# Experts in two waves: a mixture-of-experts kernel that starts its first tiles while the last batch is still being scattered

## The chip, the cores and the metric

One Trainium2 chip, one core of it. The metric is the time of one execution on the device in microseconds (us).

## The reference

Two layers over x of 4 batches x 1024 tokens x 256 numbers. The first mixes channels: attention between the columns of a batch, not between its tokens. The second sends each token to 4 of 16 experts.

```python
def attn(x):                       # x: (4, 1024, 256)
    q, k, v = x @ Wq, x @ Wk, x @ Wv
    scores = einsum('bes,bfs->bef', q.T, k.T) / sqrt(8)      # 256 x 256 for a batch
    return (softmax(scores) @ v.T).T @ Wo

def ffn(x):
    t = x * rsqrt(mean(x * x) + 1e-5) * norm_w
    logits = t @ gate_w.T + gate_b                           # 4096 x 16
    vals, idx = top_k(logits, 4)
    G = zeros.at[..., idx].set(softmax(vals))
    h = einsum('mh,eoh->emo', t, w1) + b1
    a, b = minimum(h[..., ::2], 7), clip(h[..., 1::2], -7, 7)
    y = einsum('emi,edi->emd', a * sigmoid(1.702 * a) * (b + 1), w2) + b2
    return x + einsum('me,emd->md', G, y)

x = x + layernorm(attn(layernorm(x)))
x = x + layernorm(ffn(layernorm(x)))
```

## The kernel before

The program is written out by hand: each engine has its own list of instructions, and semaphores tie the lists together. It has three stages.

**Front**, once per batch (`front(i, side)` on each engine; batches 1 and 2 in a loop, 0 and 3 beside it). A batch is 8 tiles of 128 tokens. For batch i the engines add the attention, norm, compute the gate's logits, choose four experts for each token (`choose`), the gates (`gates_of`) and the place of each choice in its expert's list (`places_of`). The list of expert e is a region of `rows`, a tensor in the chip's HBM named expert_rows; a row holds a token's normed values in two float16 parts and its number and gates. `stage_rows` (DVE) and `high_rows` (ScalarE) put together the rows of tile j in the buffer `stage[:, j]`; POOL then sends them with four indirect DMAs (`scatter`, L507), one per choice. Tiles 0 and 1 of a batch are scattered in its own front, tiles 2 to 7 in the next one's; for the last batch those follow the front. Also within the fronts, TensorE turns the weights of four experts per batch (`turn_weights`, L934), and ScalarE and DVE split them into two float16 parts that stay in the tile `W` (`high_weights` L650, `low_weights` L1234). The weights come through SP's queue (`load_expert`, L362 and L364).

**Tables**, once all four batches are counted. An expert's list is cut into tiles of 256 rows, and a step computes one tile. There are 79 steps, which is enough for any choice of experts; ones that are not needed take a region of empty rows at the end. TensorE and DVE compute for each step its first row (`step_row`), its expert (`step_mark`, `step_at`) and its biases (`step_biases`), from the counts, between DVE's last stagings. SP writes 256 empty rows behind each expert's list (L384, a loop of 17), since its last tile is seldom full; then it loads b2 eight times (L388), waits for the tables, the paddings and all scatters, and only then loads tiles.

**Experts**, steps 0 to 78 in rounds of 8 (`RING`). For each, SP (`load_tile`) reads two numbers of the tables into registers, waits for `h_done` of the step four earlier (`DATA` = 4 tile buffers), issues a transposing DMA of the tile (L405), the load of its marks (L409; token numbers and gates), and at each fourth step the biases (L414). TensorE does 24 matmuls for h (`first`, L996) and, two steps later, 12 for y (`second`, L1009). DVE clips and multiplies (L1365, L1381, L1385, L1373), ScalarE takes the sigmoid, the high part and the gate's factor (L735, L596, L745). POOL adds each half of the results to the tokens' rows of result_sums in HBM with an indirect DMA that accumulates (`send`, L553); a bounds check drops the empty rows. Four result buffers (`RESULTS`); a write waits for that of two steps earlier, into the same sums.

**Ends**, per batch: the sums are loaded, b2 is added through TensorE, and the second norm and the last addition follow. They wait for every result. POOL computes the scales for it (`ffn_scales`, L497 and L499, before the experts) and DVE splits b2 into three bfloat16 parts (L1346 to L1354, before step 0).

On SP the order is as it stands in the program: weights, paddings, b2, tiles. The same holds for every engine. So what sets the start of the experts is a few lines of SP:

```python
sp.wait_ge(tables_ready, 1)
sp.wait_ge(step_biases_ready, 1)
sp.wait_ge(pads_written, 16 * (E + 1))
for j in range(TB):
    sp.wait_ge(rows_sent[j], 16 * TOP * B)
```

Of the kernel before, what the change touches and what calls it, by code (L numbers as in the profile page):

```python
# [14 lines left out]
P = 128  # L15
# [3 lines left out]
TOP = 4  # L19
# [34 lines left out]
def moe_block(nc, x, wq, wk, wv, wo, norm_w, gate_w, gate_b, w1, b1, w2, b2, out):  # L54
# [13 lines left out]

    FIRST, SECOND = 0, 2
# [18 lines left out]
    with ExitStack() as ctx:  # L88
# [26 lines left out]
        zero_rows = sb("zero_rows", [P, ROW])  # L115
        step_at = sb("step_at", [1, SPAN], I32)
        step_row = sb("step_row", [1, SPAN], I32)
        step_mark = sb("step_mark", [1, SPAN], I32)
        pad_row = sb("pad_row", [1, E + 1], I32)
# [35 lines left out]
        tile_i = sb("tile_i", [E, 1], I32)  # L155
        tiles = sb("tiles", [E, 1], BF16)
        tiles_less = sb("tiles_less", [E, 1], BF16)
        tiles_to = sb("tiles_to", [E, 2])
        step_no = sb("step_no", [E, SPAN])
        pad_f = sb("pad_f", [1, E + 1])  # L160
        pad_base = sb("pad_base", [1, E + 1])
# [13 lines left out]
        passed, here, step_f = (xnT[0:n, m * SPAN:(m + 1) * SPAN] for m, n in enumerate((E, E, 1)))  # L175
        passed = passed.bitcast(BF16)[:, 0:SPAN]
# [33 lines left out]
        bias_raw, bias_rows = (raw1[0:E, 1].rearrange("p c n -> p (c n)")[:, i * O:(i + 1) * O] for i in range(2))  # L210
# [10 lines left out]
        pads_written = sem("pads_written")  # L221
        tile_loaded = [sem(f"tile_loaded{i}") for i in range(DATA)]
# [52 lines left out]
        passed_ready = sem("passed_ready")  # L275
        unit_biases_ready = sem("unit_biases_ready")
        steps_done = sem("steps_done")
        step_biases_done = sem("step_biases_done")
        step_biases_ready = sem("step_biases_ready")
# [30 lines left out]
        counts_row, counts_col, tiles_ahead = bank[5][0:1, 0:E], bank[5][0:E, E:E + 1], bank[5][0:E, E + 1:E + 2]  # L310
        step_expert, step_skip = bank[5][0:1, P:P + SPAN], bank[5][0:1, 2 * P:2 * P + SPAN]
# [24 lines left out]
        def _(sp):  # L336
# [32 lines left out]
            sp.wait_ge(zeros_ready, 1)  # L369
# [12 lines left out]
            with sp.Fori(0, E + 1) as e:  # L382
                at = sp.value_load(pad_row[0:1, bass.ds(e, 1)], min_val=0, max_val=ROW_MAX)
                sp.dma_start(rows[bass.ds(at, T), :].rearrange("(p n) d -> p n d", n=2),  # L384
                             zero_rows[:].unsqueeze(1).to_broadcast([P, 2, ROW])).then_inc(pads_written, 16)

            for n in range(P // E):
                sp.dma_start(b2_f[n * E:(n + 1) * E, :], b2).then_inc(b2_loaded, 16)  # L388

            sp.wait_ge(tables_ready, 1)  # L390
            sp.wait_ge(step_biases_ready, 1)
            sp.wait_ge(pads_written, 16 * (E + 1))
            for j in range(TB):
                sp.wait_ge(rows_sent[j], 16 * TOP * B)
# [21 lines left out]

            for c in range(RING):
                load_tile(0, c)
            with sp.Fori(1, ROUNDS - 1) as m:
# [42 lines left out]
        def _(pool):  # L462
# [16 lines left out]
            pool.memset(of_no_token[:, :, 1], 0.0).then_inc(consts, 1)  # L479
            pool.iota(of_no_token[:, :, 0].bitcast(I32), pattern=[[0, E]], base=N,  # L480
                      channel_multiplier=0).then_inc(consts, 1)
            pool.iota(step_no[:], pattern=[[1, SPAN]], base=0, channel_multiplier=0,
                      allow_small_or_imprecise_dtypes=True).then_inc(consts, 1)
            pool.iota(pad_base[:], pattern=[[REGION, E + 1]], base=0, channel_multiplier=0,
# [8 lines left out]
            def ffn_scales(b):  # L493


                at = slice(b * TB, (b + 1) * TB)
# [3 lines left out]
                                   ALU.mult).then_inc(ffn_scales_ready, 1)  # L500

            def scatter(b, side, j):
# [3 lines left out]
                for k in range(TOP):  # L506
                    pool.indirect_dma_start(  # L507
                        rows, bass.IndirectOffsetOnAxis(ap=row_i[:, side, j * TOP + k:j * TOP + k + 1], axis=0),
                        stage[:, j, :], None).then_inc(rows_sent[j], 16)

            def front(i, side, next_batch=True, last_batch=True):
# [13 lines left out]
                for j in range(2):  # L525
                    scatter(i, side, j)
# [13 lines left out]
            pool.wait_ge(step_biases_done, 1)  # L540
            pool.memset(gate_quarters[:, :, 3, 1, :], 0.0).then_inc(gate_parts_zeroed, 1)

            def send(m, c):
# [6 lines left out]
                for h in range(2):  # L550
                    pool.wait_ge(y_ready, 2 * (m * RING + c) + h + 1)
                    apart(pool)
                    pool.indirect_dma_start(  # L553
                        sums[c % 2], bass.IndirectOffsetOnAxis(ap=marks[:, c, h, 0:1].bitcast(U32), axis=0),
                        y_t[:, c % RESULTS, h, :], None, bounds_check=last_token, oob_is_err=False,
                        compute_op=ALU.add).then_inc(result_sent[c], 16)


            last_token = pool.to_reg(N - 1)
# [920 lines left out]
```

## Time and profile before

| | us |
|---|---|
| median of 3 runs | 667.31 (665.02 to 674.26) |
| the profiled execution | 667.96 |
| its span, first to last instruction | 666.2 |
| mean granted clock of TensorE | 0.885 |
| busy: TensorE / VectorE / ScalarE / POOL | 529.1 / 480.2 / 313.4 / 449.2 |
| step 0 of the experts begins | 282.44 |

PE is TensorE, DVE VectorE, ACT ScalarE, POOL GpSimd, SPq the DMA queue of SyncE. "L996" is line 996 of the kernel. "[36.16 <-DMA ...]" in a timeline is the idle time ahead of the instruction and what ended it. "issue" is time in which an engine waited for nothing that the profile shows. A granted clock of 1.00 is 2.4 GHz, 0.50 is 1.2 GHz. The share of DMA is the mean busy share of the core's 16 DMA engines. SP's register loads are not shown in its timeline: they are the time between its rows.

### The profile page before, as it was taken

Reading aid. Unit: us, or ns where it says so; the run is one execution under the profiler, and the core shown is the slowest. Engines: PE = TensorE matmul, PEld = TensorE weight load, DVE = VectorE, ACT = ScalarE, POOL = GpSimd, SP = SyncE. Lnnn points to the kernel's source line nnn. Section 1 sums busy time; section 2 is a strip of 40 time slices with the busy share of each in tenths; the row PEclk is TensorE's granted clock in tenths of the full one; section 3 lists DMA queues with packets and bytes.
Section 4 is the critical chain, followed back from the end, with each engine's and each line's share of the span. In section 5 each row is a group of like instructions: output and inputs, shape, how many; then the busy total and the mean of one; then the engine's idle time right before and its main releaser. Section 6 shows DMA issues by size and latency. Waiting matters only on the chain.

```text
span 666.2 us, 15525 instructions
## 1 busy us (share of the span) xinstructions
PE 529.1 (79%) x3923; PEld 454.7 (68%) x3924; DVE 480.2 (72%) x1286; ACT 313.4 (47%) x665; POOL 449.2 (67%) x364
## 2 busy tenths in 40 slices
PE   0889789689774540099999999999999999983973
PEld 0777667567663520088888888888888888872752
DVE  5236847947835660179989999999999999983675
ACT  1146346436345240035555555555555555554662
POOL 2001268768677677828878888888888878885773
PEclk9999779969766555589999999999999999996997
DMA  6991163453463357549998899998999899903783
GB/s 223 316 370 56 53 196 136 142 197 128 145 193 124 123 196 289 162 87 127 129 120 130 119 136 138 127 128 130 124 134 128 122 131 127 129 4 94 262 260 141
DMA packets 167524, 101.20 MB, mean 152 GB/s; under 512 B 118944, under 2 KB 153136, under 8 KB 167488
## 3 DMA queue, kind: packets, MB, share of 16 engines
q1 hardware_dynamic: 138592, 65.06, 41.1%
q0 software_dynamic: 28896, 35.70, 28.0%
q8 instruction: 17, 0.28, 0.2%
q14 instruction: 19, 0.16, 0.1%
HBM read 26.57 MB, written 57.18 MB: 126 GB/s over the span
## 4 chain that ended last, share of the span: by engine, by line
PE 55%; DVE 10%; SPq 9%; DMA 8%; issue 7%; POOL 7%; ACT 3%; DVEq 0%; ACTq 0%; POOLq 0%
PE bank L996 25%; PE bank L1009 13%; PE bank L874 5%; POOL expert_rows L507 5%; DMA W<-result_sums 4%; SPq L405 3%; PE bank L831 3%; PE bank L840 2%; PE bank L895 2%; DVE W L1234 2%; DMA raw<-in_L_ffn_w 2%; PE bank L934 2%; SPq L409 1%; SPq L401 1%; SPq L400 1%
## 5 line engine op out<-in xcount | busy, mean ns | idle before, releaser
L553 POOL DMA_INDIRECT result_sums<-area,marks x158 | 258.7, 1637 | 65.1 <-issue 29.2
L996 PE MATMUL bank<-area,W 128*128 128x256 f16 x1896 | 221.9, 274 | 37.2 <-DMA area<-expert_rows 37.2
L996 PEld LDWEIGHTS bank<-area,W 128*128 x1896 | 186.1, 98 | 60.9 <-issue 38.1
L507 POOL DMA_INDIRECT expert_rows<-stage,row_i x128 | 126.2, 986 | 59.1 <-issue 35.2
L1365 DVE TENSOR_SCALAR area<-bank,bias_ring 128x256 f32<-128x256 f32 x316 | 137.8, 477 | 18.5 <-PE bank L996 9.6
L1009 PE MATMUL bank<-W,area 128*128 x948 | 116.4, 273 | 1.3 <-ACT area L745 1.3
L1009 PEld LDWEIGHTS bank<-W,area 128*128 128x128 f16 x948 | 92.6, 98 | 12.6 <-issue 1.9
L745 ACT ACTIVATE area<-bank,marks 128x256 f32<-128x256 f32 x158 | 74.2, 473 | 43.3 <-PE bank L1009 41.3
L596 ACT ACTIVATE area<-area 128x512 f16<-128x512 f32 x79 | 49.8, 630 | 72.1 <-DVE area L1385 70.5
L735 ACT ACTIVATE area<-area 128x512 f32<-128x512 f32 x79 | 49.8, 630 | 61.9 <-DVE area L1365 61.2
L490 POOL TENSOR_TENSOR rstd_both<-var_eps,pow_half 128x8 f32<-128x8 f32 (+1 forms) x21 | 31.1, 1483 | 70.1 <-DVE var_eps L1105 60.3
L934 PE MATMUL bank<-ident,raw 128*128 128x128 f32 x192 | 40.2, 369 | 28.2 <-DVE W L1234 18.0
L1385 DVE SCALAR_TENSOR_TENSOR area<-area 128x512 f32<-128x512 f32 x79 | 54.7, 692 | 8.2
L1381 DVE SCALAR_TENSOR_TENSOR area<-area 128x512 f32<-128x512 f32 x79 | 54.7, 692 | 2.7
L934 PEld LDWEIGHTS bank<-ident,raw 128*128 128x128 f32 x192 | 30.9, 191 | 35.5 <-DVE W L1234 18.5
L1373 DVE TENSOR_TENSOR area<-area 128x512 f16<-128x512 f32 x79 | 53.9, 682 | 0.7 <-ACT area L596 0.7
L596 ACT ACTIVATE area<-bank 128x512 f32<-128x512 f32 x48 | 27.1, 597 | 51.7 <-PE bank L831 20.3
L650 ACT ACTIVATE W<-bank,norm_scaled 128x512 f16<-128x512 f32 x32 | 21.6, 688 | 31.6 <-PE bank L934 31.6
L576 POOL TENSOR_TENSOR W<-W 128x256 f32<-128x256 f32 x32 | 23.4, 756 | 15.4 <-DMA W<-result_sums 15.3
L874 PE MATMUL bank<-area 128*128 128x256 f32 x128 | 33.2, 425 | 0.0
L840 PE MATMUL bank<-area 128*128 128x256 f32 x128 | 30.4, 398 | 3.5 <-DVE area L1124 3.5
L874 PEld LDWEIGHTS bank<-area 128*128 128x128 f32 x128 | 27.7, 220 | 4.6
(157 smaller groups left out, 588.8 us busy)
## 6 DMA issues: line engine op xcount, KB each, us to landing
raw<-in_L_ffn_w SPq DMA_DIRECT2D x32, 256.0 KB, 3.4
result_sums<-zero_rows SPq DMA_DIRECT2D x2, 4096.0 KB, 21.2
W<-result_sums SPq DMA_DIRECT2D x32, 256.0 KB, 4.7
expert_rows<-zero_rows SPq DMA_DIRECT2D x17, 288.0 KB, 2.6
X<-in_L_attn_x SPq DMA_DIRECT2D x8, 512.0 KB, 5.2
raw<-in_L_ffn_w SPq DMA_DIRECT2D x32, 128.0 KB, 3.6
out<-W SPq DMA_DIRECT2D x8, 512.0 KB, 3.8
result_sums<-area,marks POOLq DMA_INDIRECT x158
```

What stands on the lines that cost most here:

```text
L507: pool.indirect_dma_start(rows, bass.IndirectOffsetOnAxis(ap=row_i[:, side, j * TOP + k:j * TOP + k + 1], axis=0), stage[:, j, :], None).t ...
L553: pool.indirect_dma_start(sums[c % 2], bass.IndirectOffsetOnAxis(ap=marks[:, c, h, 0:1].bitcast(U32), axis=0), y_t[:, c % RESULTS, h, :], ...
L596: return act.activation(to, of, ACT.Copy)
L745: act.activation(y_t[:, c % RESULTS, h, :], bank[4 + h][:, 0:D], ACT.Copy, scale=marks[:, c % RING, h, 1:2]).then_inc(y_ready, 1)
L874: last = pe.matmul(halves(j // 2)[j % 2], xnT[:, c, j * P:(j + 1) * P], mixer[:, c, :], start=(c == 0), stop=(c == C - 1))
L934: last = pe.transpose(to[:, c * D + q * P:c * D + (q + 1) * P], of, ident[:, :])
L996: last = pe.matmul(to, of, uT2[:, c % DATA, 2 * u_part + h, :], start=(n == 1), stop=(n == 3 * C))
L1009: last = pe.matmul(to, act_hl[:, c % 2, C * a_part + h, t * P:(t + 1) * P], W[:, bass.ds(at + (2 * W1PART + w_part * W2PART + h * D), D)], ...
L1365: last = dve.tensor_scalar(to[:, r, i * T:(i + 1) * T], h[:, i * T:(i + 1) * T], bias_ring[:, slot, C * k + i:C * k + i + 1], most * H_SCA ...
L1373: dve.tensor_tensor(act_hl[:, c % 2, C:2 * C].rearrange("p k t -> p (k t)"), b_t[:, c % 2, :], act_hl[:, c % 2, 0:C].rearrange("p k t -> p ...
L1381: dve.scalar_tensor_tensor(out=b_t[:, r, :], in0=b_t[:, r, :], scalar=(1.0 - LIMIT) * H_SCALE, in1=a_t[:, r, :], op0=ALU.max, op1=ALU.mult ...
L1385: dve.scalar_tensor_tensor(out=b_t[:, r, :], in0=b_t[:, r, :], scalar=A_SCALE / H_SCALE ** 2, in1=sig_t[:, r, :], op0=ALU.mult, op1=ALU.mu ...
```

## The change

The steps are dealt out twice. **Wave one** has 32 steps (`EARLY`, rounds 0 to 3) over tiles that the first three batches alone fill: 12288 choices in 16 lists leave at least 33 full tiles, whatever the choices. Its tables are computed inside the front of batch 3 (`tiles_of(0)`, `here_of(0)`, `rows_of(0)` on DVE; `count_rows(0)`, `count_tiles(0)`, `spread_steps(0)` on TensorE). **Wave two** has the other 47 steps; its tables are computed with the same functions between the steps of round 0, from all counts less what wave one took.

- SP: tile 0 waits for the first tables and for the scatters of batches 0 to 2 only. The loads of b2 come behind round 0; 16 paddings come one behind each tile of rounds 1 and 2; the 17th is written early, in the front. Ahead of round 4 SP waits for the second tables, the paddings and the last batch's scatters (`last_rows_sent`). b1 is loaded early, into a tile of its own.
- POOL: of the last batch's 32 scatters, 16 are issued ahead of the first result and one behind the results of each of steps 0 to 15. Result writes of wave one have no bounds check, as their tiles are full. `ffn_scales` moves into rounds 4 to 7.
- DVE: all of batch 3's rows are staged ahead of step 0. The split of b2 (`split_b2`) moves into the last round. The biases are scaled after the spreading, by two copies from PSUM, and ScalarE's copy of `step_biases` goes.
- TensorE: six small matmuls of tables in the front of batch 3, nine in round 0.

```diff
+    EARLY_ROUNDS = 4
+    EARLY = EARLY_ROUNDS * RING
+    assert EARLY * T <= N * TOP * (B - 1) // B - E * (T - 1)
+    WAVES = (slice(0, EARLY), slice(EARLY, SPAN))
...
@@ sync
+            sp.dma_start(bias_raw[:], b1).then_inc(b1_loaded, 16)
...
+            sp.dma_start(rows[ROW_MAX:ROW_MAX + T, :].rearrange("(p n) d -> p n d", n=2),
+                         no_token).then_inc(pads_written, 16)
...
-            sp.wait_ge(w_low, 3 * E)
-            sp.dma_start(bias_raw, b1).then_inc(b1_loaded, 16)
-
-            sp.wait_ge(pad_ready, 1)
-            with sp.Fori(0, E + 1) as e:
+            def pad(e):
+
                 at = sp.value_load(pad_row[0:1, bass.ds(e, 1)], min_val=0, max_val=ROW_MAX)
                 sp.dma_start(rows[bass.ds(at, T), :].rearrange("(p n) d -> p n d", n=2),
-                             zero_rows[:].unsqueeze(1).to_broadcast([P, 2, ROW])).then_inc(pads_written, 16)
-
-            for n in range(P // E):
-                sp.dma_start(b2_f[n * E:(n + 1) * E, :], b2).then_inc(b2_loaded, 16)
-
-            sp.wait_ge(tables_ready, 1)
-            sp.wait_ge(step_biases_ready, 1)
-            sp.wait_ge(pads_written, 16 * (E + 1))
-            for j in range(TB):
-                sp.wait_ge(rows_sent[j], 16 * TOP * B)
+                             no_token).then_inc(pads_written, 16)
...
+            sp.wait_ge(tables_ready, 1)
+            for j in range(TB):
+                sp.wait_ge(rows_sent[j], 16 * TOP * (B - 1))
             for c in range(RING):
                 load_tile(0, c)
-            with sp.Fori(1, ROUNDS - 1) as m:
+
+            sp.wait_ge(w_low, 3 * E)
+            for n in range(P // E):
+                sp.dma_start(b2_f[n * E:(n + 1) * E, :], b2).then_inc(b2_loaded, 16)
+
+            sp.wait_ge(pad_ready, 1)
+            with sp.Fori(1, 1 + E // RING) as m:
+                for c in range(RING):
+                    load_tile(m, c)
+                    pad((m - 1) * RING + c)
+            for m in range(1 + E // RING, EARLY_ROUNDS):
+                for c in range(RING):
+                    load_tile(m, c)
+
+            sp.wait_ge(tables_ready, 2)
+            sp.wait_ge(pads_written, 16 * (E + 1))
+            sp.wait_ge(last_rows_sent, 16 * TOP * TB)
+            with sp.Fori(EARLY_ROUNDS, ROUNDS - 1) as m:
...
@@ gpsimd
-            for j in range(2, TB):
-                scatter(B - 1, (B - 1) % 2, j)
-            for b in range(B):
-                ffn_scales(b)
...
+                    if full:
+                        pool.indirect_dma_start(sums[c % 2], to, of, None,
+                                                compute_op=ALU.add).then_inc(result_sent[c], 16)
...
+            AHEAD = TB // 2 * TOP
+            for n in range(AHEAD):
+                scatter_last(n)
             pool.wait_ge(sums_zeroed, 32)
-            for c in range(RING):
-                send(0, c)
-            with pool.Fori(1, ROUNDS - 1) as m:
+            for m in range(EARLY_ROUNDS):
+                for c in range(RING):
+                    send(m, c, full=True)
+                    if AHEAD + m * RING + c < TB * TOP:
+                        scatter_last(AHEAD + m * RING + c)
...
+            with pool.Fori(EARLY_ROUNDS, EARLY_ROUNDS + B) as m:
                 for c in range(RING):
                     send(m, c)
+                ffn_scales(m - EARLY_ROUNDS)
...
@@ tensor
             for c in range(RING):
                 step(0, c)
-            with pe.Fori(1, ROUNDS - 1) as m:
+                if c == 1:
+                    count_rows(1)
+                elif c == 3:
+                    count_tiles(1)
+                elif c == 6:
+                    spread_steps(1)
...
@@ vector
                 choose(i, lambda: fill(7, (4, 5)))
                 gates_of(i)
+                if not next_batch:
+                    rows_of(0)
                 places_of(i, side)
...
             for c in range(RING):
                 step(0, c)
+                if c == 1:
+                    tiles_of(1)
+                elif c == 4:
+                    here_of(1)
+                elif c == 6:
+                    rows_of(1)
```

How it moves the instructions, by the compiled order of each engine. **SP, behind the last weights.** Before, a padding's loop (17 times round), b2, and the first register load of tile 0 (step_row and step_mark are the tables):

```order
L379 DMA raw<-in_L_ffn_b 16x512
L382 UNCONDITIONAL_BRANCH
L382 ISA
L383 TENSOR_LOAD pad_row
L383 ISA x2
L384 ISA
L384 DMA expert_rows<-zero_rows 256x1x288
L382 REGISTER_ALU
L382 COMPARE_AND_BRANCH
L388 DMA raw<-in_L_ffn_b 16x256 x8
L400 TENSOR_LOAD step_row
```

Now, behind the loop of the weights:

```order
L387 REGISTER_ALU
L387 COMPARE_AND_BRANCH
L402 TENSOR_LOAD step_row
L402 ISA x2
L403 TENSOR_LOAD step_mark
L403 ISA x2
L407 ISA
L407 DMA_TRANSPOSE area<-expert_rows 128x4x256
```

Tile 0 stands directly behind the weights; the paddings and b2 have moved behind it. **SP, rounds 1 and 2** of the changed kernel, from the middle of one tile to the padding that follows it:

```order
L403 TENSOR_LOAD step_mark
L403 ISA x2
L32 ISA
L407 ISA
L407 DMA_TRANSPOSE area<-expert_rows 128x4x256
L411 ISA
L411 DMA marks<-expert_rows 128x2x2
L394 ISA
L394 TENSOR_LOAD pad_row
L394 ISA x2
L395 ISA
L395 DMA expert_rows<-zero_rows 256x1x288
```

Each of the 16 tiles there has a register load and a DMA of 288 KB more behind it than before. **POOL, behind the last front.** Before (L507 scatters, L553 result writes):

```order
L507 DMA expert_rows<-stage,row_i 73984x288 x48
L497 TENSOR_TENSOR ffn_rstd<-ffn_rstd,pow_half 128x8
L499 TENSOR_TENSOR ffn_bias<-x_mean_neg,ffn_rstd 128x8
...
L541 MEMSET raw 128x32x16
L553 DMA result_sums<-area,marks 4096x256 x16
L563 UNCONDITIONAL_BRANCH
```

Now (L529 scatters, L588 result writes of wave one):

```order
L529 DMA expert_rows<-stage,row_i 73984x288 x32
L588 DMA result_sums<-area,marks 4096x256 x2
L529 DMA expert_rows<-stage,row_i 73984x288
L588 DMA result_sums<-area,marks 4096x256 x2
L529 DMA expert_rows<-stage,row_i 73984x288
L588 DMA result_sums<-area,marks 4096x256 x2
```

Of the scatters that stood in one run, 16 have moved in among the result writes, one behind each pair, and the power operations (L497) have moved behind wave one.

## Rows read from the trace of the kernel before

**Rows 1.** Windows: start:end, length, busy (instructions) of PE, PEld, DVE, ACT, POOL, PEclk, DMA, GB/s
```profile
240.00:282.00 42.00, 2.42 (x11) 1.94 (x11) 8.57 (x44) 3.73 (x8) 33.51 (x35) 0.50 0.66 232
300.00:550.00 250.00, 249.17 (x2282) 222.71 (x2281) 231.69 (x447) 139.72 (x254) 206.20 (x128) 1.00 0.93 128
```

**Rows 2.** Timeline of PE around 282 and 338 us: start, us, engine, line, what, [idle before]
```profile
282.44 10.33 PE L996 MATMUL bank<-area,W 128*128 128x256 f16 x72 [36.16 <-DMA area<-expert_rows]
...
338.49 2.81 PE L996 MATMUL bank<-area,W 128*128 128x256 f16 x24 [0.83 <-DMA area<-expert_rows]
```

**Rows 3.** SP's queue: its timeline from 242 to 406 us, and the paddings' issues (ns)
```profile
242.14 28.24 SPq L384 DMA_DIRECT2D expert_rows<-zero_rows  x17
270.59 4.06 SPq L388 DMA_DIRECT2D raw<-in_L_ffn_b  x8
278.84 1.36 SPq L405 DMA_TRANSPOSE area<-expert_rows  x1
...
280.97 0.59 SPq L414 DMA_DIRECT2D bias_ring<-step_biases  x1
282.83 1.28 SPq L405 DMA_TRANSPOSE area<-expert_rows  x1
...
302.76 1.25 SPq L405 DMA_TRANSPOSE area<-expert_rows  x1
...
328.45 1.32 SPq L405 DMA_TRANSPOSE area<-expert_rows  x1
...
332.06 1.25 SPq L405 DMA_TRANSPOSE area<-expert_rows  x1
...
339.80 1.26 SPq L405 DMA_TRANSPOSE area<-expert_rows  x1
...
405.31 1.27 SPq L405 DMA_TRANSPOSE area<-expert_rows  x1
...
L384 SPq DMA_DIRECT2D expert_rows<-zero_rows x17: 550/551/617, 242.1 to 269.8; - x17
```

**Rows 4.** Timeline of POOL: scatters (L507) and result writes (L553)
```profile
224.91 1.25 POOL L507 DMA_INDIRECT expert_rows<-stage,row_i  x1 [0.30 <-issue]
...
275.01 0.96 POOL L507 DMA_INDIRECT expert_rows<-stage,row_i  x1 [0.30 <-issue]
...
296.41 1.68 POOL L553 DMA_INDIRECT result_sums<-area,marks  x1 [12.15 <-ACT area L745]
...
304.63 1.54 POOL L553 DMA_INDIRECT result_sums<-area,marks  x1 [0.30 <-issue]
```

**Rows 5.** Timeline of DVE: the end of the gates, the last weights, tables
```profile
229.94 0.29 DVE L1195 SCALAR_TENSOR_TENSOR dense<-gate_e,gate_inv 128x128 f32<-128x128 f32 x1
...
239.72 0.69 DVE L1234 SCALAR_TENSOR_TENSOR W<-bank,W 128x512 f16<-128x512 f32 x1 [0.98 <-ACT W L650]
...
243.03 0.22 DVE L1326 TENSOR_TENSOR area<-bank,step_no 1x80 f32<-1x80 f32 x1
...
243.70 0.47 DVE L1319 TENSOR_SCALAR raw<-raw 16x256 f32<-16x256 f32 x2
```

**Rows 6.** DMA queues and issues from 400 to 450 us
```profile
q0 software_dynamic: 3744, 3.15, 50.6%
q1 hardware_dynamic: 17591, 3.43, 44.4%
...
result_sums<-area,marks POOLq DMA_INDIRECT x27
area<-expert_rows SPq DMA_TRANSPOSE x13
```

**Rows 7.** Windows of the front stages, columns as in Rows 1
```profile
120.00:125.00 5.00, 3.33 (x22) 2.44 (x20) 4.86 (x25) 1.74 (x5) 4.07 (x5) 1.00 0.30 112
125.00:130.00 5.00, 1.16 (x8) 0.84 (x8) 4.72 (x19) 1.57 (x3) 4.05 (x4) 1.00 0.61 160
130.00:135.00 5.00, 4.09 (x16) 2.86 (x16) 3.65 (x11) 2.28 (x4) 3.76 (x4) 0.52 0.59 189
```

More of the change, by code:

```diff
@@ L155, in moe_block @@
         tile_i = sb("tile_i", [E, 1], I32)
+        expert_cols = sb("expert_cols", [E, 7])
+        tile_f, taken, row_base, expert_col, row_col = (expert_cols[:, n:n + 1] for n in range(5))
+        early_to = expert_cols[:, 5:7]
         tiles = sb("tiles", [E, 1], BF16)
[L157 to L161, printed above, removed]
+        tiles_to = sb("tiles_to", [E, 2, 2])
+        step_no = sb("step_no", [E, MOST])
+        passed = sb("passed", [E, MOST])
+        here = sb("here", [E, MOST])
+        pad_base = sb("pad_base", [1, E])
         AREA = 4 * TB * D + 2 * D
@@ L524, in front @@
                     scatter(i - 1, 1 - side, 7)
-                for j in range(2):
-                    scatter(i, side, j)
+                if next_batch:
+                    for j in range(2):
+                        scatter(i, side, j)
             power(1, 1)
@@ L1029, in _ @@
                 step(0, c)
-            with pe.Fori(1, ROUNDS - 1) as m:
+                if c == 1:
[4 more added lines that the diff above has]
+                    spread_steps(1)
+            with pe.Fori(1, EARLY_ROUNDS) as m:
+                for c in range(RING):
+                    step(m, c)
+            pe.wait_ge(tables_ready, 2)
+            with pe.Fori(EARLY_ROUNDS, ROUNDS - 1) as m:
                 for c in range(RING):
@@ new lines, in rows_of @@
+            def rows_of(w):
+                at = WAVES[w]
+                n = at.stop - at.start
+                dve.wait_ge(steps_done, w + 1)
+                link(dve.scalar_tensor_tensor(out=step_row[:, at], in0=step_shift[w][:, 0:n], scalar=float(LAST),
+                                              in1=step_no[0:1, 0:n], op0=ALU.add, op1=ALU.add))
+                dve.tensor_scalar(step_row[:, at], step_row[:, at], float(LAST), float(T), ALU.min, ALU.mult)
+                dve.tensor_scalar(step_mark[:, at], step_expert[w][:, 0:n], 2.0, None, ALU.mult)
+                dve.tensor_scalar(step_at[:, at], step_expert[w][:, 0:n], float(WE), None, ALU.mult)
+                for k, (op0, by, op1, then) in enumerate(((ALU.mult, H_SCALE, ALU.bypass, None),
+                                                          (ALU.add, 1.0, ALU.mult, H_SCALE))):
+                    last = dve.tensor_scalar(step_biases[:, at, C * k:C * (k + 1)].rearrange("p s k -> p k s"),
+                                             unit_biases[w][:, C * k:C * (k + 1), 0:n], by, then, op0, op1)
+                last.then_inc(tables_ready, 1)
@@ L1256, in front @@
                 gates_of(i)
+                if not next_batch:
+                    rows_of(0)
                 places_of(i, side)
@@ L1348, in _ @@
[L1348 to L1354 removed]
+            for j in range(2, TB):
+                stage_rows(B - 1, (B - 1) % 2, j)
+            dve.wait_ge(staged, TB * B)
```

217 lines of the change are left out of this document (115 added, 102 removed).

## The prediction

> **What bounds the kernel now.** I read the page's forty slices first: they show one hole in TensorE, from about 240 us on, in the middle of a kernel that is otherwise dense. The windows put numbers to it [rows 1]: in the 42 us from 240 to 282 TensorE is busy 2.42 us at a granted clock of 0.50 (the 1.2 GHz level), while from 300 to 550 it is busy 249.17 of 250 us at 1.00 (2.4 GHz). So there are two regimes: a gap of 40 us, and an expert stage in which TensorE sets the pace. One step is 36 matmuls, and 2282 in 250 us are 63.4 steps, 3.94 us each.
>
> The timeline of TensorE says what ended the gap [rows 2]: step 0 begins at 282.44 us, after 36.16 us of waiting for the transposed tile. That tile is the last link of a chain. POOL's scatters of the last batch end at 275.97, landing 2.5 us later, and SP lets the first tile go only then [rows 3, 4]. SP itself was busy until 270.4 with 17 paddings, and until 274.7 with the eight loads of b2 [rows 3]. DVE had its last piece of expert weights ready at 240.41 [rows 5]. Everything that TensorE needs, other than rows of tokens, is there 42 us before it starts.
>
> The third reading is SP's own pace in the stage, since the change puts the paddings there [rows 3]. At first, tiles 0 to 7 are issued from 278.84 to 302.76, 3.42 us each. Then it is slower: tiles 7 to 13, 302.76 to 328.45, 4.28 each. From tile 16 (339.80) to tile 33 (405.31) it is 3.85 each. TensorE wants one per 3.94, so SP has 0.1 us of slack per step, and at step 14 TensorE did wait 0.83 us for a tile [rows 2]. SP is the second bound, close behind TensorE.
>
> **The start.** In the changed order the SP queue has nothing between the last weight load and tile 0 but two waits: for the first tables, and for the scatters of three batches. The third batch's last scatter ends at 226.16 [rows 4]. The tables come from DVE behind the gates, whose last instruction ends at 230.23 [rows 5]. The new table code adds, behind that, four operations like those at 243.03 (0.22 us) and two bias copies like the pair at 243.70 (0.47 us) [rows 5]: with their gaps 1.5 us. The two earlier parts (tile counts, the marks of each step) lie where DVE waits for ScalarE or for the logits, so I cost them at nothing; without that cover they would be some ten operations of 0.22, 2 us. First tables at 231.7, then 1.27 us for two register loads (from 281.56 to 282.83, [rows 3]): tile 0 goes at 233.0. TensorE's start is then set by the weights: 240.41 + 1.5 = 241.9, say 242.0, where it was 282.44. Gross gain **40.4 us**. The first steps run at the low clock in both kernels.
>
> **What SP does in wave one.** Tiles 0 to 7 at 3.42 us: 233.0 + 27.4 = 260.4. Then the b2 loads, 4.06 us: 264.4. Then tiles 8 to 23, each with a padding. A padding was 28.24 / 17 = 1.66 us in a loop of its own; its issue alone is 0.55, and one register load is half of 1.27, together 1.19 [rows 3]. Unrolled among the tiles it is between these; I take 1.35. A tile is 3.85 (the same queue beside full traffic), so a pair is 5.2 us. Both ends for the range: 3.42 + 1.19 = 4.6, and 4.28 + 1.66 = 5.9. It can't cost less than nothing, since every padding is an issue and a load more and nothing is taken out of a tile's.
>
> Tile 24 is issued at 264.4 + 16 x 5.2 = 347.6. A tile was used 3.6 us after its issue began in quiet (278.84 to 282.44) and 6.4 us in traffic (332.06 to 338.49) [rows 2, 3]; in traffic is nearest: step 24 starts at **354.0**. Before, step 14 started at 338.49, so step 24 at 338.49 + 10 x 3.94 = 377.9. The gain left is **23.9 us**. Unhindered, step 24 would have started at 377.9 - 40.4 - 0.8 = 336.7, and the rest of 17.3 us is waiting for tiles, in small pieces of 1.2 us per step, from about step 14 to step 24. With the ends of the range: 264.4 + 73.6 + 3.6 = 341.6, a gain of 36.3; and 264.4 + 94.4 + 6.4 = 365.2, a gain of 12.7.
>
> After tile 24 SP issues at 3.85 again and TensorE at 3.94: the debt is not paid back, and does not grow.
>
> **What lies beside it, at no cost.** The second set of tables costs TensorE nine small matmuls in round 0, and DVE some fifteen operations of about 0.22 us, 3.5 us. DVE is busy 231.69 of 250 us in the stage [rows 1], 0.29 us free per step. That would delay TensorE by some 2.5 us, but step 24 waits for its tile all the same: the delay is swallowed by the wait. If SP's stall goes, these 2.5 us are late next. At the border of the waves SP waits for the last scatters and paddings: the paddings end with tile 23, and the scatters with step 15's results, so it is met before tile 32 is due.
>
> **POOL.** A scatter costs 0.96 + 0.30 us and a result write 1.54 + 0.30 [rows 4], so steps 0 to 15, with two writes and one scatter, ask for 4.94 us of POOL. The first write comes 14.0 us after step 0 starts (282.44 to 296.41): at 256. The sixteen steps end on POOL at 335, where TensorE alone would want 319. Four result buffers give back some 7 us, so POOL would hold TensorE for 9 us by step 16. That is time in which SP's tiles come nearer, and it ends before SP's 17.3: the two are not added. A write without a bounds check is in no row; it lies between a scatter's 0.96 and 1.54, and I take 1.54, the nearer operation. At 0.96 POOL asks 3.8 and the point falls away. Queued behind POOL's writes is nothing but more writes.
>
> **The tail.** Four power pairs move into rounds 4 to 7, 2.1 us of POOL in a round that has 8 x 0.25 free; the split of b2 moves into DVE's last steps, four pieces of 0.75 us against 0.29 free. I take **+1.0 us**, between 0 and 3.
>
> **The sum.** It is made against the profiled execution, 667.96 us (span 666.2 and 1.76 around it); the median of three is 667.31, so they stand within 0.1%. 667.96 - 23.9 + 1.0 = **645.1 us**.
>
> **Rivals.** *SP keeps up* (18%): a pair costs 4.6 or less, the DMA queue has less to do than before at that point, and TensorE hardly waits. Then 667.96 - 40.4 + 2.5 + 1.0 = 631 us, or 633 by the lower end above. Against it: SP had only 0.1 us per step to spare.
>
> *The 16 DMA engines saturate* (20%). From 400 to 450 the hardware queue takes 44.4% for 13 tiles, 1.71 us each, and the software queue 50.6% for 27 writes, 0.94 each [rows 6]: a step asks 3.6 of 3.94 us. From 240 to 282 the engines are busy 0.66 x 42 = 27.7 us for 232 GB/s x 42 = 9.7 MB, so a padding (0.29 MB) is 0.83 us and a scatter (0.15 MB) 0.42 [rows 1]. Round 1 then asks 3.6 + 0.83 + 0.42 = 4.85 us per step, and round 2 4.4, under SP's 5.2. But when the engines were full, SP needed 4.28 per tile; then a pair costs 5.9, and the time is 667.96 - 12.7 + 1.0 = 656 us.
> The Trainium skill (DMA: Bandwidth & Descriptors, "Issuing engines are not separate DMA queues") says that transfers begun by different engines end on the same 16 DMA engines and interleave there, so spreading them saves only sequencer time. The trace agrees in that the two queues' shares add up to 95%. By that rule alone wave one could not go below 4.85 us per step in round 1 and 4.4 in round 2: tile 24 at 264.4 + 38.8 + 35.2, used 6.4 later, and 636 us in all; it is SP's sequencer that makes it more.
>
> *Slower: TensorE's clock falls in wave one* (5%). With 3.94 us of work in 5.2, TensorE is busy 76% of rounds 1 and 2. Rows of the front stages [rows 7]: busy 3.33 of 5 us kept 1.00; busy 1.16 of 5 was followed by 0.52. A step at the low level lasts 7.9 us instead of 5.2, 2.7 more. Nine such steps eat the gain; if it held for all of rounds 1 and 2 and the start of 3 (18 steps) the kernel would take 645 + 49 = 694 us. For it speaks only that the waits recur in every step.
>
> *No gain, because the start does not move* (1%): SP's waits could be met late. The order shows nothing ahead of tile 0 that ends after 232.
>
> **The numbers.** Forecast 56% (time 637 to 652), SP keeps up 18%, DMA engines 20%, clock 5%, start 1%. A measurement of this kernel can tell about 2% from no change, that is below 654 or above 681. The forecast and the first rival lie below 654, and two fifths of the second: 0.82 faster. The rest of that rival and the last one give 0.13 same, the clock 0.05 slower. Predicted 645; the range 631 to 658 runs from the first rival to a little beyond the second's 656.
>
> **What would show it.** In the changed profile: the first expert matmul at about 242; transposes 3.4 us apart in round 0 and 5.2 in rounds 1 and 2; TensorE waiting for tiles 15 us or more in all between steps 10 and 24, and hardly before and after; POOL's scatters gone from the gap; a clock of 1.00 from about 252 on. It is wrong if TensorE waits for ScalarE or POOL there instead, if transposes are closer than 4.6 us with no waits, or if step 24 starts outside 342 to 365.

## The result: 0.7% slower

| | before | changed |
|---|---|---|
| median of 20 runs, us | 667.2 (662.4 to 674.3) | 672.6 (667.0 to 678.6) |
| profiled execution, us (span) | 667.96 (666.2) | 671.23 (669.5) |
| step 0 begins | 282.44 | 242.44 |
| step 24 begins | 377.9 | 367.41 |
| the last result write ends | 608.06 | 612.67 |

The ratio is 1.0069, with a 95% interval of 1.0042 to 1.0095: slower, by less than a measurement with few runs could tell. It leaves out the one execution of each kernel that lay more than 1.5% above its fastest, and compares means. 645 was forecast. The start came 40.0 us earlier, as forecast; 29.5 of those were gone by step 24, and by the last result write the kernel was 4.6 us behind.

The page of the changed kernel, its shares and four lines of its slices:

```profile
PE 538.5 (80%) x3939; PEld 455.8 (68%) x3940; DVE 481.3 (72%) x1301; ACT 308.1 (46%) x664; POOL 457.9 (68%) x366
...
PE   0889789689774679878667999999999899961974
...
POOL 2001268768667668888886688888788788885764
PEclk9999779869766569989899999999999999995898
DMA  6992153454353458999998999777777797812794
```

The hole in PE is gone. In its place PE has many slices of 6 to 8 where it had 9: first from 250 to 370 us, and again behind 500.

Its windows (start:end, length, busy of PE, PEld, DVE, ACT, POOL, PEclk, DMA share, GB/s), which answer to [rows 1]:

```profile
250.00:300.00 50.00, 43.79 (x380) 37.21 (x379) 40.68 (x92) 21.62 (x42) 41.16 (x30) 0.97 0.93 165
300.00:350.00 50.00, 37.61 (x319) 30.93 (x317) 32.80 (x63) 19.76 (x36) 41.47 (x29) 0.97 0.98 172
350.00:400.00 50.00, 44.90 (x407) 39.49 (x408) 40.60 (x79) 24.44 (x45) 36.10 (x23) 1.00 0.96 140
400.00:450.00 50.00, 50.00 (x461) 44.81 (x459) 46.38 (x91) 28.26 (x51) 41.63 (x28) 1.00 0.85 121
...
550.00:600.00 50.00, 42.73 (x382) 36.05 (x380) 44.52 (x99) 22.54 (x46) 41.56 (x26) 1.00 0.66 91
```

Read POOL's column: 41.2 to 42.0 us of 50 in every window but one (41.95 and 41.82 in the two left out), whether PE is busy 37.61 or 50.00. That is no 83% of an engine with room: between two indirect DMAs of POOL there are 0.30 us even when the next one waits for nothing [rows 4], so 25 DMAs in 50 us take 7.5 more. POOL's queue has next to no gap in these windows. Only from 350 to 400 does it have some 7 us free: 36.10 busy, and 0.30 for each of 23.

PE's timeline, steps 0, 8, 10, 16 and 24 (compare [rows 2]):

```profile
242.44 7.30 PE L1053 MATMUL bank<-area,W 128*128 128x256 f16 x48 [2.59 <-DMA area<-expert_rows]
...
277.14 2.79 PE L1053 MATMUL bank<-area,W 128*128 128x256 f16 x24 [1.80 <-DMA area<-expert_rows]
...
289.75 4.42 PE L1053 MATMUL bank<-area,W 128*128 128x256 f16 x24 [3.58 <-DMA area<-expert_rows]
...
321.91 4.21 PE L1053 MATMUL bank<-area,W 128*128 128x256 f16 x24 [3.48 <-DMA area<-expert_rows]
...
367.41 2.79 PE L1053 MATMUL bank<-area,W 128*128 128x256 f16 x24 [1.58 <-DMA area<-expert_rows]
```

From step 8 on nearly each step waits for its tile. SP's timeline says why: tile 8, tiles 14 and 15 with the padding between them, and tiles 24 and 32, the two ends of round 3 (compare [rows 3]):

```profile
270.97 1.46 SPq L407 DMA_TRANSPOSE area<-expert_rows  x1
...
305.53 1.30 SPq L407 DMA_TRANSPOSE area<-expert_rows  x1
307.10 0.39 SPq L411 DMA_DIRECT2D marks<-expert_rows  x1
308.35 0.59 SPq L395 DMA_DIRECT2D expert_rows<-zero_rows  x1
310.74 1.28 SPq L407 DMA_TRANSPOSE area<-expert_rows  x1
...
363.05 1.32 SPq L407 DMA_TRANSPOSE area<-expert_rows  x1
...
391.35 1.25 SPq L407 DMA_TRANSPOSE area<-expert_rows  x1
```

Tiles 8 to 24 take (363.05 - 270.97) / 16 = 5.76 us each, tiles 24 to 32 without paddings 3.54. A padding costs SP's queue 2.2 us: 0.60 of issue, 1.01 for its register load ahead of it, and a gap to the next tile of 1.95 where tiles without a padding have 1.48 (means of 16 and of 8). The pair shown is a short one, 5.21; the sixteen run from 5.16 to 6.47. In this stretch SP waited 0.6 us in all for other engines, and never for a result, so the time is its own.

In wave two the waits are of another kind. The longest of them from 480 to 620 us (who waited for what: us in total, times, longest), and POOL's timeline around one scale pair and at its last write:

```profile
ACT area L787 <- DMA result_sums<-area,marks: 40.9, 22, 4.9
```

```profile
443.11 1.76 POOL L591 DMA_INDIRECT result_sums<-area,marks  x1 [0.30 <-issue]
444.32 2.28 POOL L523 TENSOR_TENSOR ffn_rstd<-ffn_rstd,pow_half 128x8 f32 x1
446.77 0.68 POOL L525 TENSOR_TENSOR ffn_bias<-x_mean_neg,ffn_rstd  x1 [0.17 <-POOL ffn_rstd L523]
448.06 1.62 POOL L591 DMA_INDIRECT result_sums<-area,marks  x1 [0.61 <-issue]
...
611.12 1.55 POOL L591 DMA_INDIRECT result_sums<-area,marks  x1 [0.30 <-issue]
```

ScalarE can't scale a result, since the result buffer of four steps earlier has not been written out. Before, it never waited for that in the stage. SP waits as well: a tile's marks go into a buffer that the results of eight steps earlier must have left, and from 400 to 610 us SP stood 20.6 us for that, in 15 waits, where in the kernel before it stood 4.1, in 6. And a scale pair holds the writes from 444.87 to 448.06, 3.2 us; four of them are 12.8.

So a second theory stood beside the forecast's own. **Theory S**: only SP's queue took the gain. **Theory Q**: POOL's queue is the floor of the whole stretch. Before, it held 158 writes in 311.65 us (296.41 to 608.06), 1.97 each with its gap, as much as half a step of TensorE (3.94 / 2). That equality alone proves nothing, since TensorE feeds POOL; what counts is how little of it is waiting: the writes are 258.7 us and the 0.30 between them 47, so 5 to 6 us were free in 311. And in TensorE's gap POOL was not waiting but working, on scatters and scale pairs: it stood still for 12.15 us only, ahead of its first write [rows 4]. An early start of TensorE gives POOL those 12 us and what was free in the stage, and no more.

Added up from POOL's timelines, in us, the stretch from its first result write to the end of its last:

| | first write | last ends | writes (158) | scatters | other work | between them |
|---|---|---|---|---|---|---|
| before | 296.41 | 608.06 | 258.7 | 0 | 0 | 53.0 |
| changed | 257.98 | 612.67 | 263.7 | 17.3 | 12.2 | 61.5 |

The first write came 38.4 us earlier. The stretch behind it grew by 43.0: 17.3 for 16 scatters, 12.2 for four scale pairs and a small job, 5.0 of longer writes, and 8.5 between them, of which 6 are waiting.

### The profile page after: what moved, and what is told of

It reads as the page before. It is cut to its first block, busy times and chain, and to the rows that moved or that the text cites. A ratio compares the mean times of both kernels' runs of the same rounds, so it can differ in the third digit from the quotient of the medians.

```text
span 669.5 us, 15439 instructions
## 1 busy us (share of the span) xinstructions
PE 538.5 (80%) x3939; PEld 455.8 (68%) x3940; DVE 481.3 (72%) x1301; ACT 308.1 (46%) x664; POOL 457.9 (68%) x366
## 4 chain that ended last, share of the span: by engine, by line
PE 38%; SPq 15%; issue 13%; DMA 12%; DVE 10%; POOL 7%; ACT 3%; POOLq 0%; DVEq 0%; ACTq 0%
PE bank L1053 14%; PE bank L1066 6%; POOL result_sums L591 5%; DMA result_sums<-area,marks 5%; PE bank L916 5%; SPq L407 4%; PE bank L873 3%; PE bank L882 2%; PE bank L937 2%; SPq L403 2%; DMA area<-expert_rows 2%; DMA raw<-in_L_ffn_w 2%; SPq L402 2%; DMA W<-result_sums 2%; PE bank L976 2%
## 5 line engine op out<-in xcount | busy, mean ns | idle before, releaser
L1053 PE MATMUL bank<-area,W 128*128 128x256 f16 x1896 | 224.9, 276 | 29.0 <-DMA area<-expert_rows 28.6
L591 POOL DMA_INDIRECT result_sums<-area,marks x94 | 157.0, 1670 | 31.9 <-issue 25.5
L529 POOL DMA_INDIRECT expert_rows<-stage,row_i x128 | 128.5, 1004 | 60.9 <-issue 33.6
L588 POOL DMA_INDIRECT result_sums<-area,marks x64 | 106.7, 1667 | 27.1 <-issue 13.5
L787 ACT ACTIVATE area<-bank,marks 128x256 f32<-128x256 f32 x158 | 71.7, 472 | 71.5 <-DMA result_sums<-area,marks 40.9
L1126 PE MATMUL bank<-W,ident 128*128 128x256 f32 x64 | 21.8, 426 | 13.3 <-POOL W L622 13.3
(162 smaller groups left out, 628.4 us busy)
## 6 DMA issues: line engine op xcount, KB each, us to landing
result_sums<-zero_rows SPq DMA_DIRECT2D x2, 4096.0 KB, 20.6
```

The source lines that it names most:

```text
L529: pool.indirect_dma_start(rows, bass.IndirectOffsetOnAxis(ap=row_i[:, side, j * TOP + k:j * TOP + k + 1], axis=0), stage[:, j, :], None).t ...
L588: pool.indirect_dma_start(sums[c % 2], to, of, None, compute_op=ALU.add).then_inc(result_sent[c], 16)
L591: pool.indirect_dma_start(sums[c % 2], to, of, None, bounds_check=last_token, oob_is_err=False, compute_op=ALU.add).then_inc(result_sent[c ...
L787: act.activation(y_t[:, c % RESULTS, h, :], bank[4 + h][:, 0:D], ACT.Copy, scale=marks[:, c % RING, h, 1:2]).then_inc(y_ready, 1)
L1053: last = pe.matmul(to, of, uT2[:, c % DATA, 2 * u_part + h, :], start=(n == 1), stop=(n == 3 * C))
```

## The experiments

Each was timed beside the kernel before, on one of three chips, so ratios are the better comparison across chips. The kernel before took 665.0 us on that of runs 1 to 4, 666.7 on that of runs 5, 6, 7 and 9, and 665.4 on that of runs 8, 10 and 11.

**1. Scale pairs into wave one.**

```diff
+            SCALES_AT = (20, 22, 24, 26)
...
                         scatter_last(AHEAD + m * RING + c)
+                    if m * RING + c in SCALES_AT:
+                        ffn_scales(SCALES_AT.index(m * RING + c))
...
-                ffn_scales(m - EARLY_ROUNDS)
```

> The changed kernel, but POOL computes the four scale pairs behind steps 20, 22, 24 and 26, where it waited for ScalarE (some 8 us between 350 and 380 us), not in rounds 4 to 7, where each costs 3.2 us between two result writes. Theory Q (POOL's queue, gapless in wave two, sets the end): the last result write ends 8 to 12 us earlier, about 661 to 665 us in all. Theory S (only SP's queue in wave one cost the gain, the rest is TensorE's own pace): no more than 3 us less, 670 or above.

Measured: 662.2 us, ratio 0.997 (0.994 to 1.001). The last write ends at 601.8, 10.9 us earlier than in the change, with step 24 at 367.54 as there. For Q, whose 661 to 665 it meets, while S wanted 670 or more. The size is less sure than it looks. Of the 10.9 us in the two traces, 6.0 are writes that took less in all (257.7 us against 263.7), and two executions of one and the same kernel (runs 9 and 10) differ by 6.8 in that. By the ratios, 0.997 against 1.0069, the edit is worth 1.0%, some 6 us.

**2. Paddings from ScalarE's queue.**

```diff
@@ sync, rounds 1 and 2
                     load_tile(m, c)
-                    pad((m - 1) * RING + c)
@@ scalar, behind the steps of rounds 1 and 2
+                at = act.value_load(pad_row[0:1, bass.ds(e, 1)], min_val=0, max_val=ROW_MAX)
+                act.dma_start(rows[bass.ds(at, T), :].rearrange("(p n) d -> p n d", n=2),
+                              zero_rows[:].unsqueeze(1).to_broadcast([P, 2, ROW])).then_inc(pads_written, 16)
```

> The changed kernel, but the 16 paddings of rounds 1 and 2 are issued by ScalarE (same bytes, same rounds), so that SP's queue has only tiles. Theory S: tiles are 3.8 us apart in rounds 1 and 2, step 24 starts at 343 to 348 us where it was 367, and the whole gains those 20 us: about 652. Theory Q: step 24 starts earlier as well, but POOL has only its own idle time to give back, some 8 to 10 us, so the kernel takes 662 to 665 and ScalarE waits for result writes from wave one on. Theory D (the 16 DMA engines, busy 0.98 there, set the pace of rounds 1 and 2): step 24 stays at 360 or later.

Measured: 668.6 us, ratio 1.003 (1.0005 to 1.006). Step 24 starts at 358.1, not at 343 to 348: 9 us of the 20. And the longest waits from 250 to 400 us are no longer for tiles (the last line is SP's own):

```profile
ACT area L779 <- DMA result_sums<-area,marks: 34.3, 16, 5.6
...
PE bank L1056 <- DMA area<-expert_rows: 5.4, 6, 1.4
...
SPq L405 <- DMA result_sums<-area,marks: 17.1, 12, 4.8
```

S falls. Q's mechanism is seen: ScalarE waits for writes in wave one already, and so does SP, which in the change waited for none up to 400 us. Its 17.1 us of waiting for POOL's results, 10.3 of them between tiles 8 and 24, hold back the tiles, which come 4.70 us apart from tile 8 to tile 24, and not 3.8, though the paddings are gone. But Q's number is missed too: the time is above its 662 to 665, and POOL's last write ends at 613.1, no earlier than in the change. For D, the 16 DMA engines, step 24 had to stay at 360 or later, and it came at 358.1, which is close. Their share rose to 1.07 from 300 to 350 us, so this run alone doesn't exclude them; runs 6 and 8 do better.

**3. Both.** The two edits together.

> Both edits together: paddings from ScalarE, scale pairs behind steps 20 to 26. Theory S: TensorE runs at its pace from 242 us on, about 636 us. Theory Q: POOL's work behind its first result write is 158 writes at 1.97 us, 16 scatters at 1.3 and 12.8 of scales, 345 us from 257, so the last write ends at about 602 and the kernel takes 658 to 661, no better than the two edits' smaller gain suggests.

Measured: 661.8 us, ratio 0.995 (0.992 to 0.998); the last write ends at 603.9. TensorE's step 24 starts at 353.8, 14 us earlier than in run 1, and the time is the same as there within the intervals. Both numbers lie about 1 to 2 us above Q's (602, and 658 to 661) and far from S's 636. Fourteen microseconds of earlier steps have nowhere to go but into POOL's backlog: it had 1.1 us of idle time left behind its first write, over and above the 0.30 of each gap, against 6.5 in run 1.

**4. The kernel before, with its scale pairs moved late.** One part of the change alone.

```diff
-            for b in range(B):
-                ffn_scales(b)
...
+            with pool.Fori(4, 4 + B) as m:
+                for c in range(RING):
+                    send(m, c)
+                ffn_scales(m - 4)
```

> The kernel before with one part of the change alone: the four scale pairs move from the gap ahead of the experts into rounds 4 to 7. Theory Q (POOL has no slack in the stage, a write costs 1.97 us with its gap, as much as TensorE's half step): 9 to 13 us slower, 676 to 680. My term in the prediction (0.25 us free per step, 8 steps a round): 0 to 3 us slower, 667 to 670.

Measured: 680.0 us, ratio 1.023 (1.019 to 1.028), 15 us slower, a little more than Q's 9 to 13. The trace has both halves of it, the pair (2.9 to 3.8 us between two writes here, where 0.3 is usual) and the wait that it causes from 400 to 620 us, which the kernel before doesn't have:

```profile
451.07 2.71 POOL L497 TENSOR_TENSOR ffn_rstd<-ffn_rstd,pow_half 128x8 f32 x1
453.95 0.20 POOL L499 TENSOR_TENSOR ffn_bias<-x_mean_neg,ffn_rstd  x1 [0.17 <-POOL ffn_rstd L497]
455.38 1.61 POOL L551 DMA_INDIRECT result_sums<-area,marks  x1 [1.22 <-ACT area L750]
```

```profile
ACT area L750 <- DMA result_sums<-area,marks: 36.3, 16, 4.6
```

No byte was moved by this edit, only POOL's time. The four holes are 3.76 (451.62 to 455.38), 3.73, 3.73 and 2.87 us, 12.9 more than four usual gaps, and the last write ends 12.8 us later than in the kernel before (620.87): all of it arrives at the end.

**5 to 8. Half of POOL's writes left out.** In these only the first half of each tile's results is added to the sums. That takes POOL off the floor, and shows what is under it. It takes the bytes of those writes away too, so a difference between a full and a half kernel is not POOL's alone; the half kernels are compared with each other.

```diff
-                for h in range(2):
-                    pool.wait_ge(y_ready, 2 * (m * RING + c) + h + 1)
+                for h in range(1):
+                    pool.wait_ge(y_ready, 2 * (m * RING + c) + 2)
```

(and 16 for 32 in the waits for result_sent). The kernel before, the change, the change with the edits of runs 2 and 1, and the change with run 2's alone:

> The kernel before, but POOL writes only the first half of each step's results (79 writes where there were 158; the second half of each tile is left out of the sums). It is the base for the next two. Theory Q and theory S agree: in the kernel before TensorE sets the pace from 282 us on, so only the tail behind the last step gets shorter, 3 to 6 us: 660 to 664.

> The changed kernel with the same half of the writes left out, which takes some 150 us of POOL's work out of the stage. Theory Q: with POOL no longer the floor, the two waves bring what SP's queue leaves of the early start: step 24 at 350 to 362 us, no loss behind it, and 15 to 27 us less than half_before: 635 to 648. Rival (the gain was lost to something else than POOL in wave two): within 5 us of half_before.

> Half of the writes left out, paddings from ScalarE, scale pairs behind steps 20 to 26. Theory Q: neither SP nor POOL holds TensorE now, so nearly the whole early start of 40 us is kept: 30 to 38 us less than half_before, 624 to 633. Rival (the 16 DMA engines or the added table work keep it): 640 or more.

> The changed kernel with half of the result writes left out and the paddings issued by ScalarE; the scale pairs stay in rounds 4 to 7. Against the run with the paddings on SP (653.2) it has SP's queue alone relieved. If SP's pairs at 5.7 us are what held step 24 at 371 there: step 24 at 340 to 346 and 627 to 632 in all, the same as with the scale pairs moved too, since POOL has time for them. If the scale pairs cost anything by themselves with POOL half empty: 634 or more.

| half of the writes | us | ratio to before (interval) | step 24 | from there to the last write's end |
|---|---|---|---|---|
| 5: before | 658.3 | 0.988 (0.983 to 0.993) | 375.3 | 223.5 |
| 6: changed | 653.2 | 0.980 (0.975 to 0.985) | 370.9 | 226.2 |
| 8: changed, paddings from ScalarE | 628.8 | 0.947 (0.942 to 0.953) | 343.4 | 226.8 |
| 7: the same, scale pairs early | 628.4 | 0.945 (0.940 to 0.950) | 342.2 | 226.2 |

Run 5 is below its range by 2 us. Its last column is 6.6 us shorter than in the full kernel (230.1), so the second halves of the writes cost something behind step 24 there already. Run 6 was a miss: 635 to 648 was expected, with step 24 at 350 to 362, and only 5 us came, as the rival on record had it, whose loss lies elsewhere than in wave two. The last column says the same: behind step 24 nothing is lost now beyond 3 us, where the full change lost 15. What is left is lost ahead of it. With POOL relieved, SP's queue still takes the gain, and it does so with the DMA engines a quarter idle. A window of run 6:

```profile
300.00:350.00 50.00, 38.21 (x312) 30.92 (x310) 31.53 (x61) 19.14 (x35) 19.51 (x16) 0.93 0.76 142
```

Its tiles 8 and 24 are issued at 275.79 and 366.81: 5.69 us each, as in the change with the engines at 0.98. So the pair's price is SP's own. Run 8 confirms it: same bytes, paddings elsewhere, tiles 4.17 us apart, 3.3% less by the ratios (24.4 us by the medians of two chips; run 7, on the chip of run 6, is 24.8 below it), and its windows are close to TensorE's pace:

```profile
300.00:350.00 50.00, 47.28 (x423) 40.30 (x422) 42.55 (x83) 25.56 (x48) 24.53 (x18) 1.00 0.98 184
350.00:400.00 50.00, 50.00 (x460) 44.81 (x459) 46.43 (x90) 28.09 (x51) 19.61 (x14) 1.00 0.71 102
```

The DMA share is 0.98 there and PE 47.28 of 50. The engines were full, moved more than in the change (184 GB/s against 172), and TensorE lost little. Run 7 adds nothing to run 8 that can be told (0.4 us): a scale pair costs the kernel only where POOL is the floor.

**9 to 11. Less work in POOL's chain.** The scale pairs of batches 0 to 2 go to the head of the next batch's front, where POOL waits for variances; the last stays behind step 20.

```diff
                 if last_batch:
+                    ffn_scales(i - 1)
                     scatter(i - 1, 1 - side, 2)
```

With the paddings from ScalarE (run 9, and the same kernel again as run 10), and with them on SP (run 11):

> Nothing left out: paddings from ScalarE, and the scale pairs of batches 0 to 2 in the next batch's front, where POOL waits 2 to 3 us for the variances, the last one behind step 20. Theory Q: POOL's chain behind 257 us gets shorter by three pairs, 9 us, and gives up to 3 us back in the fronts: 653 to 657. Theory S: as the run with both edits, 660 to 663, since TensorE was not held by the pairs.

> The best version so far again, with more rounds: paddings from ScalarE, scale pairs in the fronts and behind step 20. Theory Q: 0.980 to 0.990 of the kernel before.

> The changed kernel, nothing left out, paddings on SP as in the change; only the scale pairs move: three into the fronts, the last behind step 20. Theory Q: POOL's chain is the floor, and SP's late tiles in wave one leave it idle for some 8 us: 658 to 662, a little above the same with the paddings on ScalarE. If SP's queue mattered as much as POOL's: 665 or more.

Measured: 657.6 us, ratio 0.985 (0.980 to 0.991); again 654.8, 0.984 (0.979 to 0.989); paddings on SP 656.7, 0.987 (0.982 to 0.992). Run 9 is 0.6 us above Q's range, run 10 inside it, run 11 1 us below it. Moving the paddings, worth 24 us under half the writes, is worth nothing that can be told under all of them: step 24 starts at 353.43 (run 10) against 369.37 (run 11), and the times differ by some 2 us. The version with everything moved is the best here, 1.6% faster than the kernel before with nothing left out, though run 11 can't be told from it.

## Why the prediction was wrong

**The start** came at 242.4 for 242.0, by luck. Tile 0 was issued at 237.75 where 233.0 was worked out. The third batch's last scatter does not end at 226.16: tile 7 of a batch is scattered late in the next front, behind the other tiles of that batch. In the kernel before, the first row here is the fourth scatter of that tile and the last of the third batch, and the second row is the fourth batch's first; 32 scatters from it on end at 275.97:

```profile
232.65 0.96 POOL L507 DMA_INDIRECT expert_rows<-stage,row_i  x1 [0.30 <-issue]
234.75 0.96 POOL L507 DMA_INDIRECT expert_rows<-stage,row_i  x1 [1.14 <-DVE stage L1222]
```

In the changed kernel it ends at 234.02, and SP stood 4.1 us for it ahead of tile 0:

```profile
SPq L421 <- DMA expert_rows<-stage,row_i: 4.1, 1, 4.1
```

So TensorE's start was set by tile 0, for which it waited 2.59 us, and not by the weights, whose last piece was ready at 241.21. The two ends happened to lie 1.2 us apart.

**Tile 24** came at 367.4 for 354.0, beyond the upper end of 365.2. The mechanism was the one forecast, SP's queue, and the 13.4 us are terms of its chain. The largest is the pair of tile and padding: 5.2 us taken, 5.76 measured. Of the two parts the tile was 3.54 (3.85 taken) and the padding 2.2 (1.35 taken, and 1.66 was the upper bound). A padding in a loop of its own had cost 1.66, and I took that for its ceiling; between tiles the gaps ahead of and behind it are longer. That is 8.9 us in 16 pairs. Another 4.8 are the late tile 0, which goes through SP's chain in full, and 1.8 lie between tile 0 and tile 8, mostly the two register loads behind b2 (1.80 us from 269.17 to 270.97), which the sum left out. Against them, tile 24 was used 4.4 us after its issue and not 6.4. TensorE's clock took nothing here: step 24 waited 1.58 us for its tile. The rival in which the DMA engines do this gave the nearer number, for a reason that runs 5 to 8 exclude.

**"After tile 24 the debt does not grow"** and **"the tail: +1.0"** are where the sign was lost. From step 24 to the last write the kernel before took 608.06 - 377.9 = 230.2 us, the changed one 612.67 - 367.41 = 245.3. The step that failed reads "2.1 us of POOL in a round that has 8 x 0.25 free". A pair costs 3.2 us among writes and not 2.1, and the 0.25 us per step don't exist: I had subtracted two writes of 1.84, the shortest, from 3.94. The mean write is 1.64 with 0.30 behind it, which leaves 0.06 us of a step, 0.5 of a round. Run 4 measures the term alone: 15 us for 0 to 3.

**Under it lies an error of reading.** The prediction's first part treats the 40 us gap as time in which the kernel waits, because TensorE did, and takes all of it as gross gain. It looked for what TensorE waited for, and not for what POOL did meanwhile. POOL's part worked out "9 us by step 16, and it ends before SP's 17.3: the two are not added". That rests on POOL catching up afterwards, with slack that isn't there. Runs 2 and 3 show it not catching up: of the 9 and 14 us by which their step 24 came earlier than without that edit, nothing is left in the last write's end, and by the ratios the time is 0.3% and 0.2% less, which is within the intervals.

**The rivals.** "SP keeps up" gave 631 us; with SP relieved and all writes kept it is 668.6. No rival had POOL as the bound of the whole stage, and the slower side was given to the clock alone, with 5%. The clock did fall, for two groups of 24 matmuls and not for rounds.

**The sum, with what was measured.** 645.1 forecast, + 13.4 (step 24) + 15.1 - 1.0 (behind it) - 1.3 (the ends were that much shorter: 58.1 us from the last write to the end of the span before, 56.8 now) = 671.3, where the profiled execution took 671.23.

**Run 2 added up.** POOL's last write is as late there as in the change, though its idle time behind the first write is 7 us smaller. The first write came 2.7 us later in that execution, the 158 writes took 3.1 us more, the other work 1.4 and the scatters 0.5. Its profiled execution is also 2.9 us above the median of the ten.

What stays open is why writes take longer in one execution than in another: 270.2 us for the 158 in run 9 and 263.4 in run 10, the same kernel, so an effect of an edit on them below some 7 us can't be read from one trace. In runs 2 and 3 the share of the 16 DMA engines is 1.07 and 1.04 from 300 to 350 us, and how much of the waiting for results there is their landing, and not POOL's queue, was not separated. Nor was it tried whether fewer, larger indirect DMAs would lower the floor itself.

## What to carry to other kernels

Where one engine waits in a long gap, list what every other queue does in it before the gap counts as gain: as long as that queue's work stays the same, what is gained is at most its idle time over the whole stretch, here 12 us of the 40 and 5 in the stage. The best version gained 10.5. Judge a queue's slack by the mean length of its work over the stage and the usual gap behind it (here 1.64 and 0.30), against the pace of the bound; the shortest one in a timeline shows slack that is not there. A small job moved from a gap into a queue that runs at the bound's pace costs its full length, and can be had back by putting it where that queue truly waits. And when an event on another queue is a term of the start, find the last instruction that raises the awaited count in the program first, and then its row.

## What the runs showed of the hardware

- TensorE's granted clock after short waits. In the changed kernel two groups of 24 matmuls took 4.42 and 4.21 us instead of 2.79, both behind waits of 3.5 us; the granted clock from 289 to 296 us is 0.76, and 1.00 from 296 to 300. A wait of 1.91 (at 339.52) was followed by a group of 2.79. The length of the last wait doesn't decide it alone. A group of run 6, behind 2.06 us, was slow, and one of run 1, behind 2.84, was not:

```profile
338.45 4.46 PE L1053 MATMUL bank<-area,W 128*128 128x256 f16 x24 [2.06 <-DMA area<-expert_rows]
...
331.21 2.79 PE L1055 MATMUL bank<-area,W 128*128 128x256 f16 x24 [2.84 <-DMA area<-expert_rows]
```

  In the changed kernel and in run 6 the group of 24 behind a slow one took 2.78 to 2.79 us each time, so a slow group cost 1.4 to 1.7 us beside the wait. Why one group was slow and another not is not shown.
- A POOL power operation of 128x8 took 1.64 to 1.85 us in the gap of the kernel before (275.99 to 283.52), and 2.25 to 2.73 among the steps; with its product and the gaps, a pair of 1.9 to 2.1 us became one of 2.6 to 3.8.
- An accumulating result write on POOL cost the same with and without a bounds check: 1.555 us (median of 94, with) and 1.567 (median of 64, without), so the 0.6 us over a scatter's 0.96 are not the check:

```profile
L591 POOL DMA_INDIRECT result_sums<-area,marks x94: 1538/1555/2079, 414.4 to 611.1; - x94
...
L588 POOL DMA_INDIRECT result_sums<-area,marks x64: 1552/1567/2083, 258.0 to 412.1; - x64
```

- A share of 0.98 of the 16 DMA engines was no bound by itself: TensorE was busy 47.28 of 50 us under it in run 8. What came with it: a result write landed after 5.9 us there (median of 12, 300 to 350 us), and after 4.1 in run 6, where the share was 0.76 (median of 8).
